# A fused projection and quantized feed-forward kernel: two unused products at the start, moved conversions and zeros, a split last output

### What does this kernel compute?

```python
def cond(x, mapping, W, b, lora_As, lora_Bs):        # 512 -> 512
    A, Bm = lora_As[mapping], lora_Bs[mapping]       # one adapter of rank 16 a batch
    return einsum('bti,oi->bto', x, W) + b + einsum('btr,bro->bto', einsum('bti,bir->btr', x, A), Bm) * 2.0

def ffn(y, ...):                                     # 512 -> 1376 -> 512, 4-bit weights
    w_gu = sc[g_idx] * (wq - (zq[g_idx] + 1))        # gate and up, groups of 128 rows
    gate, up = split(einsum('bsh,hf->bsf', y, w_gu), 1376)
    return einsum('bsf,fh->bsh', silu(gate) * up, w_down)   # w_down likewise

out = x + ffn(cond(x, ...))                          # x is (128, 32, 512) float32
```

### Which lines change?

Six edits. (1) TensorE first runs two products from x's first quarter into a bank that nothing reads before it is written again. (2) x's first quarter is rounded by VectorE, ahead of its work on adapter rows, in place of ScalarE. (3) The first three tiles of gate-up weights are converted by ScalarE, after it takes the adapters and ahead of its branch, in place of GpSimd. (4) VectorE prepares the second set of gate-up zeros after both maskings of ranks. (5) The last tile's down products stand in another order. (6) The last output bank is scaled and stored in two halves of 256 tokens.

```diff
+C_WEIGHT = C_ONES + 2                # a column of BIAS among the constants
+OUT_PARTS = [(j, slice(0, TOKENS)) for j in OUT_ORDER[:-1]] + [(LAST_BANK, tokens) for tokens in HALVES]
...
@@ SyncE
-            for i, j in enumerate(OUT_ORDER):
+            for i, (j, tokens) in enumerate(OUT_PARTS):
                 sp.wait_ge(out_made, i + 1)
-                sp.dma_start(outT[j * P:(j + 1) * P, :], x_in[:, j, :]).then_inc(out_stored, 16)
+                sp.dma_start(outT[j * P:(j + 1) * P, tokens], x_in[:, j, tokens]).then_inc(out_stored, 16)
...
@@ GpSimd
             make_ratios()
-            for m in range(PREPARED):
-                gate_up_weights(m)
...
@@ ScalarE
-            for k in range(KT):
+            w_high(0)
+            for k in range(1, KT):
                 x_high(k)
                 w_high(k)
+            def first_weights(m):
+                act.wait_ge(gu_summed, m + 1)
+                act.activation(gu_w[:, m, :], gu_sum[:, m, :].bitcast(U8), ACT.Identity, bias=weight_bias
+                               ).then_inc(first_gu_made, 1)
+
             for g in range(LG):
                 take_adapters(g)
             act.wait_ge(columns_loaded, 16)
+            for m in range(PREPARED):
+                first_weights(m)
...
@@ VectorE
+            def first_x_high():
+                dve.wait_ge(x_loaded[0], 16)
+                dve.tensor_copy(x_hi[:, 0, :], x_in[:, 0, :]).then_inc(first_x_hi_made, 1)
...
+            first_x_high()
             adapter_rows()
...
             prepare_down_zeros(0)
-            prepare_gate_up_zeros(1)
             ranks_masked(0)
             sum_gate_up(2)
             ranks_masked(1)
+            prepare_gate_up_zeros(1)
...
-                    for j in OUT_ORDER:
+                    for j, tokens in OUT_PARTS:
                         dve.wait_ge(down_filled[j], FT)
-                        dve.scalar_tensor_tensor(x_in[:, j, :], down_ps[:, j, :], s_d[:, j, D_GROUPS - 1:],
-                                                 x_in[:, j, :], ALU.mult, ALU.add).then_inc(out_made, 1)
+                        dve.scalar_tensor_tensor(x_in[:, j, tokens], down_ps[:, j, tokens], s_d[:, j, D_GROUPS - 1:],
+                                                 x_in[:, j, tokens], ALU.mult, ALU.add).then_inc(out_made, 1)
...
@@ TensorE
+            pe.wait_ge(x_loaded[0], 16)
+            for _ in range(2):
+                pe.matmul(gu_ps[:, 0, 0:LN], x_in[:, 0, 0:P], x_in[:, 0, 0:LN], start=True, stop=True)
+
             cond_high(0)
             cond_low(0)
...
                     down(m - 1, FIRST_HALF)
-                    down_high(m, 0)
+                    for j in FIRST_HALF:
+                        down_high(m, j)
+                    for j in FIRST_HALF:
+                        down_low(m, j)
                     down(m - 1, (1,))
-                    down_low(m, 0)
-                    down(m, (3,))
+                    down(m, (1,))
                     down(m - 1, (2,))
-                    down(m, SECOND_HALF)
+                    down(m, (2,))
```

More of the change, by code:

```diff
@@ L61 @@
 C_ONES = 0
-C_BIAS = C_ONES + 2
+C_WEIGHT = C_ONES + 2
+C_BIAS = C_WEIGHT + 1
 C_GU = C_BIAS + KT
@@ L85 @@
 LAST_BANK = OUT_ORDER[-1]
+HALVES = (slice(0, TOKENS // 2), slice(TOKENS // 2, TOKENS))
+OUT_PARTS = [(j, slice(0, TOKENS)) for j in OUT_ORDER[:-1]] + [(LAST_BANK, tokens) for tokens in HALVES]
 SCALAR_ONLY = range(0, 6)
@@ L151, in adaln_ffn @@
         ones = columns_sb[:, C_ONES:C_ONES + 2]
+        weight_bias = columns_sb[:, C_WEIGHT:C_WEIGHT + 1]
         bias_col = columns_sb[:, C_BIAS:C_BIAS + KT]
@@ L182, in adaln_ffn @@
         x_hi_made, x_lo_made, wc_hi_made = sem("x_hi_made"), sem("x_lo_made"), sem("wc_hi_made")
-        wc_lo_made = sem("wc_lo_made")
+        wc_lo_made, first_x_hi_made = sem("wc_lo_made"), sem("first_x_hi_made")
         a_turned, a_made = sem("a_turned"), sem("a_made")
@@ L186, in adaln_ffn @@
         cond_filled, y_hi_made, y_lo_made = sem("cond_filled"), sem("y_hi_made"), sem("y_lo_made")
-        gu_summed, gu_made = sem("gu_summed"), sem("gu_made")
+        gu_summed, gu_made, first_gu_made = sem("gu_summed"), sem("gu_made"), sem("first_gu_made")
         d_summed, d_made = sem("d_summed"), sem("d_made")
@@ L214, in in_both_forms, with gu_made_of, x_hi_of @@
                 run(False)
+        def gu_made_of(m):
+            return (first_gu_made, m + 1) if m < PREPARED else (gu_made, m + 1 - PREPARED)
+        def x_hi_of(k):
+            return (x_hi_made, k) if k else (first_x_hi_made, 1)
         def gu_bank(m, half):
@@ L292, in _ @@
             load_q_d_tail()
-            for i, j in enumerate(OUT_ORDER):
+            for i, (j, tokens) in enumerate(OUT_PARTS):
                 sp.wait_ge(out_made, i + 1)
-                sp.dma_start(outT[j * P:(j + 1) * P, :], x_in[:, j, :]).then_inc(out_stored, 16)
-            sp.wait_ge(out_stored, 16 * KT)
+                sp.dma_start(outT[j * P:(j + 1) * P, tokens], x_in[:, j, tokens]).then_inc(out_stored, 16)
+            sp.wait_ge(out_stored, 16 * len(OUT_PARTS))
         @block.gpsimd
@@ L494, in form @@
                     y_high(KT - 1)
-                    act.wait_ge(gu_made, PREPARED)
+                    act.wait_ge(first_gu_made, PREPARED)
                     for m in range(FT):
@@ L516, in settle @@
                 dve.wait_ge(dve_step, steps[0])
+            def first_x_high():
+                dve.wait_ge(x_loaded[0], 16)
+                dve.tensor_copy(x_hi[:, 0, :], x_in[:, 0, :]).then_inc(first_x_hi_made, 1)
             def x_low(k):
-                dve.wait_ge(x_hi_made, k + 1)
+                dve.wait_ge(*x_hi_of(k))
                 dve.tensor_tensor(x_lo[:, k, :], x_in[:, k, :], x_hi[:, k, :].bitcast(F32),
@@ L614, in sum_gate_up @@
                 if m >= SUM_SLOTS:
-                    dve.wait_ge(gu_made, m - SUM_SLOTS + 1)
+                    dve.wait_ge(*gu_made_of(m - SUM_SLOTS))
                 dve.tensor_tensor(gu_sum[:, m % SUM_SLOTS, 0:n].rearrange("p (g n) -> p g n", g=GU_GROUPS),
@@ L791, in form @@
                     dve.wait_ge(general_done, FT)
-                    dve.tensor_tensor(x_in[:], x_in[:], down_ps, ALU.add).then_inc(out_made, KT)
+                    dve.tensor_tensor(x_in[:], x_in[:], down_ps, ALU.add).then_inc(out_made, len(OUT_PARTS))
             in_both_forms(dve, form)
@@ L812, in cond_high @@
             def cond_high(k):
-                cond_part(k, wc_hi, x_hi, (wc_hi_made, k + 1), (x_hi_made, k + 1))
+                cond_part(k, wc_hi, x_hi, (wc_hi_made, k + 1), x_hi_of(k))
                 cond_part(k, wc_hi, x_lo, (wc_hi_made, k + 1), (x_lo_made, k + 1))
             def cond_low(k):
-                cond_part(k, wc_lo, x_hi, (wc_lo_made, k + 1), (x_hi_made, k + 1))
+                cond_part(k, wc_lo, x_hi, (wc_lo_made, k + 1), x_hi_of(k))
             def turn_adapters(g):
@@ L862, in gate_up @@
                     if g == 0:
-                        pe.wait_ge(gu_made, m + 1)
+                        pe.wait_ge(*gu_made_of(m))
                     if m == 0:
@@ L1018 @@
     columns = np.ones((P, COLUMNS), np.float32)
+    columns[:, C_WEIGHT] = BIAS
     columns[:, C_BIAS:C_BIAS + KT] = tile_order(a["L0_cond_b"], 0).reshape(KT, P).T
```

### Where does the old version spend its time?

The page is one execution under the profiler, slowest core; times in us unless marked ns, Lnnn a source line. Parts: engine busy times, 40 slices in busy tenths (PEclk is TensorE's granted clock), DMA queues, the critical chain, the costliest instruction groups (busy, mean ns, idle before and its releaser), DMA issues.

```text
span 95.2 us, 1220 instructions; the slowest of 8 cores (94.2 to 95.2 us)
## 1 busy us (share of the span) xinstructions
PE 84.6 (89%) x354; PEld 65.7 (69%) x354; DVE 73.3 (77%) x145; ACT 59.6 (63%) x96; POOL 44.1 (46%) x54
## 2 busy tenths in 40 slices
PE   0049999999799999999999999999999999999930
PEld 0037788878388777778787787868878887768810
DVE  0250887499757997999989998999999877799570
ACT  0451633400077878878879789796978778688200
POOL 1077324044310208995837659474773827248000
PEclk9999999999999999999999999999999999999996
DMA  2979999739997000000000000000000000000064
GB/s 15 297 139 313 273 280 271 214 93 189 214 245 172 0 3 7 0 0 0 0 3 0 0 7 0 0 0 0 0 0 0 3 0 7 0 0 3 0 259 182
DMA packets 4711, 7.60 MB, mean 80 GB/s; under 512 B 1024, under 2 KB 2272, under 8 KB 4704
## 3 DMA queue, kind: packets, MB, share of 16 engines
q1 hardware_dynamic: 3520, 5.35, 21.9%
q10 hardware_dynamic: 864, 1.12, 4.1%
q0 software_dynamic: 320, 1.05, 3.9%
HBM read 6.46 MB, written 1.05 MB: 79 GB/s over the span
## 4 chain that ended last, share of the span: by engine, by line
PE 67%; DMA 15%; DVE 8%; SPq 4%; issue 2%; DVEq 0%
PE psum L873 22%; PE psum L876 21%; DMA q_gu_sb<-q_gu 15%; PE psum L898 10%; PE psum L890 10%; PE psum L851 3%; DVE x_in L736 3%; DVE gu_sum L616 2%; SPq L274 2%; DVE q_gu_sb L600 1%; DVE ranks L630 1%; SPq L248 1%; DVE zw_gu L559 0%; DVE z_gu_sb L565 0%; SPq L253 0%
## 5 line engine op out<-in xcount | busy, mean ns | idle before, releaser
L873 PE MATMUL psum<-y_hi,gu_w 128*128 128x512 f32 (+1 forms) x88 | 35.8, 407 | 0.0
L876 PE MATMUL psum<-y_lo,gu_w 128*128 128x512 f32 (+1 forms) x88 | 34.7, 394 | 0.0
L669 DVE TENSOR_SCALAR psum<-psum,ratios 128x512 f32<-128x512 f32 (+1 forms) x31 | 22.9, 756 | 3.0 <-PE psum L876 2.6
L438 ACT ACTIVATE psum<-psum,ratios 128x512 f32<-128x512 f32 (+1 forms) x33 | 21.4, 668 | 3.7 <-PE psum L876 3.6
L457 ACT ACTIVATE psum<-psum,ratios 128x512 f32<-128x512 f32 x34 | 20.5, 661 | 2.5 <-PE psum L898 2.5
L873 PEld LDWEIGHTS psum<-y_hi,gu_w 128*128 128x128 f32 (+1 forms) x88 | 16.3, 185 | 6.7 <-ACT psum L438 1.2
L876 PEld LDWEIGHTS psum<-y_lo,gu_w 128*128 128x128 f32 (+1 forms) x88 | 16.4, 186 | 3.3
L325 POOL TENSOR_SCALAR gu_w<-gu_sum 128x1024 fp32r<-128x1024 uint8 (+1 forms) x11 | 11.4, 1037 | 15.6 <-DVE gu_sum L616 15.5
L890 PE MATMUL psum<-x_hi,d_w 128*128 128x512 f32 (+1 forms) x44 | 17.2, 395 | 0.0
L898 PE MATMUL psum<-x_lo,d_w 128*128 128x512 f32 (+1 forms) x44 | 17.2, 395 | 0.0
L333 POOL TENSOR_SCALAR d_w<-d_sum 128x512 fp32r<-128x512 uint8 (+1 forms) x11 | 7.0, 632 | 14.3 <-DVE d_sum L624 14.2
(11 more groups left out here) (57 smaller groups left out, 87.3 us busy)
## 6 DMA issues: line engine op xcount, KB each, us to landing
x_in<-xT SPq DMA_DIRECT2D x4, 256.0 KB, 7.5
wc_in<-wcT ACTq DMA_DIRECT2D x4, 256.0 KB, 8.1
outT<-x_in SPq DMA_DIRECT2D x4, 256.0 KB, 2.3
q_gu_sb<-q_gu SPq DMA_DIRECT2D x4, 192.0 KB, 8.6
q_gu_sb<-q_gu SPq DMA_DIRECT2D x2, 304.0 KB, 5.6
q_d_sb<-q_d SPq DMA_DIRECT2D x2, 224.0 KB, 4.9
zw_gu<-z_gu SPq DMA_DIRECT2D x1, 256.0 KB, 13.9
zw_gu<-z_gu SPq DMA_DIRECT2D x1, 192.0 KB, 13.1
```

The source lines that it names most:

```text
L438: act.activation(gu_ps[0:n, bank, :], gu_ps[0:n, bank, :], ACT.Copy, scale=r_gu[0:n, m, 0, g:g + 1]).then_inc(gu_passed[bank], 1)
L669: dve.tensor_scalar(gu_ps[0:n, bank, :], gu_ps[0:n, bank, :], r_gu[0:n, m, 1, g:g + 1], None, ALU.mult).then_inc(gu_passed[bank], 1)
L873: pe.matmul(out, w, y_hi[:, g, :], start=(g == 0), stop=False, skip_group_check=(g > 0))
L876: pe.matmul(out, w, y_lo[:, g, :], start=False, stop=True, skip_group_check=(g > 0)).then_inc(gu_filled[bank], 1)
```

### How fast was the old version?

| what | value |
|---|---|
| median of 3 runs | 97.67 us (97.31 to 97.68) |
| the profiled execution's own time | 97.25 us |
| its span on the slowest core (6) | 95.2 us; all cores 94.2 to 95.2 |
| busy in the span | PE 84.6 us, DVE 73.3, ACT 59.6, POOL 44.1 |
| granted TensorE clock, mean | 0.990 on core 6 |
| first gather of adapter rows issued | 5.09 us (landing 9.2 us later) |
| adapter rows turned by TensorE | from 15.78 us |
| last output product ends | 91.4 us |

### What happened to the run time?

The edit saved 1.2% of the run time.

| | before | after |
|---|---|---|
| median, 4 runs each | 97.58 us (97.31 to 97.68) | 96.34 us (96.14 to 96.81) |
| ratio | | 0.9884, 95% interval 0.9841 to 0.9927 |
| profiled execution, own time | 97.25 us | 96.81 us, the longest of its four |
| its span, slowest core | 95.2 us (core 6) | 94.6 us (core 4) |
| its spans, mean of eight cores | 94.7 us | 93.5 us |

What follows compares the result with a forecast made beforehand. The prediction took TensorE's unbroken stretch to the last product as the bound; 1.0 us at the front, 0.1 from unused products and 0.2 at the end sum to 1.3 us, so 96.4 us, range 95.8 to 97.4.

Steps and rivals of the forecast that it cites:

- What bounds the kernel: TensorE, from 28.2 us to the last product: never idle, so gain comes only from that stretch's start and what follows it.
- VectorE's chain to the second masking of ranks was the gate: Front: the masking, finished at 25.68 us, releases the adapter products at 25.73; it should end near 24.45, 1.23 us earlier.
- Which edit lifts it: Front: moving the second gate-up zeros (22.94 to 24.17 us on VectorE) behind the masking ends it 1.23 us earlier.
- ScalarE's new work fits: ScalarE, third tile: conversion 1.1 us, first y_hi about 25.4 us, asked for about 26.9; 0.1 us off for tighter fit.
- The unused products, 0.1 us counted: TensorE's start: about 1.7 us of products may bring the fast rate forward; 0 to 0.3 us gain, 0.1 put in.
- The new end, 0.2 us counted: Last output step, 0.75 us, cut in two: half the last store's bytes, one more 0.35 us issue; gain 0.1 to 0.3.
- The 1.0 us: Gain at the front: 1.1 us kept, less 0.1 for the tighter fit.
- The feared slower case: Start: x late, VectorE's rounding delays gathers up to 1.5 us, TensorE waits, ScalarE delays y_hi: 98.2 us; slower 0.10.

### Why the prediction of 96.4 us was right in its sum and wrong in its terms

The measured outcome: 97.58 to 96.34 us, ratio 0.9884 (0.9841 to 0.9927), inside the predicted 95.8 to 97.4 us. The main cause is that the first three weight conversions left GpSimd, where they had held up two instructions of VectorE by 1.44 us on the way to the masking that TensorE waits for. With that edit alone the kernel took 0.9899 of the time before (0.9854 to 0.9944).

**What bounds the kernel: right.** The prediction said that TensorE works without a break from the adapter products to the last product, so that only the start of that stretch and what follows it count. From the first gate-up product to the end of the last output product took 63.60 us before and 63.57 us after, in the mean of eight cores. The first gate-up product came 1.10 us earlier (27.47 to 26.37 us) and the mean span shrank by 1.17 us.

**That VectorE's chain to the second masking of ranks was the gate: right.** From the first rank product to the first gate-up product took 7.61 us before and 6.87 us after. 6.87 us was also measured with the conversions alone moved, and with both moves, so it is TensorE's own pace. The gate cost 0.74 us in the mean, 0.12 to 1.10 us over the cores, and 1.09 us on the slowest core, from which the prediction read. The rest of the 1.10 us, 0.36 us, came with an earlier first rank product and is discussed below.

**Which edit lifts it: wrong, and this is the step that failed.** The prediction took 1.23 us of work on gate-up zeros off the chain, by its move behind the masking, and kept 1.0 of it; the conversions' move it booked only as a risk for ScalarE, 0.1 us of loss. The move of the zeros alone gave a ratio of 0.9996 (0.9979 to 1.0013). The prediction looked at the product that the masking releases and not at the next thing that VectorE owes TensorE, the low part of y. Behind the masking the zeros stood ahead of that, and their first instruction ran beside a conversion of GpSimd, 1.16 us in place of 0.43: on one core VectorE finished them at 26.36 us, needed 1.05 us to pass its branch and start y_lo, and TensorE waited 1.01 us for it.

The move of the conversions, 0.1 us of loss by the prediction, is worth the 1 per cent. In the kernel before, VectorE's second sum of weights and zeros took 1.14 us and an unpacking of down zeros 1.02 us, both begun 0.21 us after a conversion of GpSimd (1.08 and 1.09 us) and ended 0.27 and 0.14 us after it. Without it they take 0.43 and 0.29 us. When GpSimd ran unused conversions of the same form from another tile while ScalarE made the weights, 1.14 and 1.02 us were back, the first gate-up product came at 27.41 us, and the mean span of the cores was 94.66 us, against 94.71 before and 93.78 with the conversions moved and nothing in their place (the times, 97.14 and 96.70 us against one run of 97.11 us of the kernel before, are too few to decide). With the zeros moved alone, the flip of their bits began 0.16 to 0.77 us after a conversion and took 1.16 to 0.55 us, and it ended 0.27 to 0.29 us after it on all eight cores: its end follows GpSimd's, wherever it began.

The profile before held this: the sum appears twice in a row with one shape, at 0.43 and at 1.14 us, and I read neither against GpSimd's rows.

The Trainium skill's page "SBUF — State Buffer", section "Who interferes with whom", says that a VectorE instruction with two SBUF inputs, and `tensor_scalar` in a two-port mode, share a port pair with GpSimd, and that whichever comes second blocks fully. The traces agree that a VectorE instruction that comes second is held: the sum has two SBUF inputs, the unpacking is a `tensor_scalar` (no run shows its mode), and a flip of VectorE that began 0.10 us ahead of a conversion kept its 0.27 us. Blocked fully, that conversion should have been 0.17 us longer, the rest of the flip; it took 1.09 us, against 1.05 for the third one, so the trace bears the rule out for VectorE and only in part for GpSimd.

**ScalarE's new work fits: right.** A conversion takes ScalarE 1.15 us (1.1 predicted). The first y_hi waits for TensorE's adapter product, not for the conversion: 0.92 us of idle ahead of it on core 0 of the kernel after, 1.12 us on core 4.

**The unused products, 0.1 us counted: not to be told from nothing.** The two products of x's first quarter, whose result nothing reads, took 2.08 us (1.7 predicted) and began at 3.5 to 4.0 us. The prediction said that TensorE would then wait for later loads, and it did. Timeline of core 3 of the kernel after, one of the cores on which the fast products came early:

```profile
3.75 2.08 PE L850 MATMUL psum<-x_in 128*128 128x256 f32 x4 [3.75 <-DMA x_in<-xT]
...
6.25 1.76 PE L831 MATMUL psum<-x_hi,wc_hi 128*128 128x512 f32 x4 [0.41 <-ACT wc_hi L424]
...
7.85 1.07 PE L831 MATMUL psum<-x_lo,wc_hi 128*128 128x512 f32 x4
...
8.76 1.07 PE L831 MATMUL psum<-x_hi,wc_lo 128*128 128x512 f32 x4
...
10.86 1.19 PE L831 MATMUL psum<-x_hi,wc_hi 128*128 128x512 f32 x4 [1.04 <-ACT wc_hi L424]
```

Its first twelve products are done 1.04 us before the second quarter of the weights is rounded. On core 6 the slow rate lasted to nearly 10 us all the same. The products came to be 0.23 us apart between 7.7 and 12.7 us on the sixteen cores of the two kernels with the unused products, and between 9.5 and 12.6 us on the 48 cores of the six without; five of the sixteen were ahead of all 48. No effect of this on the first rank product is shown. In the mean that came at 19.50 us after, and at 19.70 us in the kernel after with the conversions and the zeros put back; five kernels without the unused products and the kernel before lie between 19.41 and 19.86 us. So the 0.36 us above is within what the landing of loads scatters, and neither these products nor the rounding on VectorE are shown to give or cost anything. They were not tried alone. Beside the old front, they and the new end together gave a ratio of 0.9997 (0.9975 to 1.0019).

**The new end, 0.2 us counted: not to be told from nothing.** The last output bank is scaled and stored in two halves, and the last tile's products stand in another order. From the last product's end to the end of the span took 3.60 and 3.57 us with the new end and 3.52 to 3.70 us with the old (mean of eight cores, six kernels). The prediction priced the last store by itself. But the stores are one stream. Rates from 88 to 96 us in slices of 0.2 us, kernel before, core 6:

```profile
DMA  0000000000000001899999999999970000000000
GB/s 0 0 0 0 0 0 0 0 0 0 0 0 0 0 0 51 338 379 389 379 379 399 369 348 389 399 348 420 379 277 0 0 0 0 0 0 0 0 0 0
```

and kernel after, core 4:

```profile
DMA  0000000000000069999999999999600000000000
GB/s 0 0 0 0 0 0 0 0 0 0 0 0 0 0 236 399 389 348 389 389 379 369 399 369 348 338 333 353 205 0 0 0 0 0 0 0 0 0 0 0
```

Both move 1.05 MB in about 3 us without a gap; the last half waits behind the others, and the last full slices, with the halves, move 333 to 353 GB/s where those ahead of them move 348 to 399. By these slices only an earlier first store, or a faster stream, could bring the end forward; neither was tried.

So the 1.0 + 0.1 + 0.2 us of the prediction came out, in the means of the cores, as 0.74 from the gate, 0.36 from where the first rank product happened to fall, and 0.05 or less at the end. That the total of 1.3 us met the 1.24 us measured is luck. The 1.0 us was the length of the zeros less small deductions, and the zeros alone gave nothing. What the gate gives back is set by how far TensorE can go ahead, 0.74 us, and not by how much is taken off VectorE's chain (1.44 us by the conversions, 1.23 us more by the zeros); the length of the zeros lay near it by chance. And 0.3 us counted for the start and the end stood in for what is scatter.

**The feared slower case did not come.** It was that x lands late, VectorE's rounding of it holds up the gathers of adapter rows, and TensorE waits for them. x's first quarter was read 3.3 us after its issue on core 4, not 2.1 us (the prediction's figure is the least over x's loads and the output's stores, and is a store's). VectorE rounded it in 0.43 us, and the first gather began at 5.41 us on core 4, 0.3 us later than before on core 6; the adapter rows landed at about 15.4 us (8.4 us, the median of the two, after the second gather's issue at 7.04), before TensorE reached them at 16.8 us.

### What carries over to other kernels?

Compare equal instructions of one engine within a trace: where the same shape takes 0.43 us once and 1.14 us another time, look at what the neighbour on GpSimd was doing before moving work about. Work moved from ahead of one release must be followed to the next thing that the same engine owes, branches included; here a move that made the long stretch start 1.0 us earlier was worth nothing. And halving a last store that joins a stream already at full rate gained nothing that could be measured here.

### What did the runs show of the hardware that was not expected?

- VectorE instructions held by GpSimd: 0.43 to 1.14 us (two uint16 inputs, 128x512), 0.29 to 1.02 us (uint32, 128x256, one input) and 0.43 to 1.16 us (uint32, 128x512), begun 0.16 to 0.35 us after a conversion of GpSimd. The profile shows no wait for it: the instruction begins on time and is long, and it ends 0.14 to 0.29 us after the conversion. GpSimd's own conversions took 1.04 to 1.09 us, and 1.23 us once.
- VectorE's last instruction ahead of its branch and its first behind it lay 1.04 to 1.05 us apart on all eight cores of the kernel after, and of the kernels with both moves and with the zeros alone moved; what that first instruction reads had been ready by then. Between them the program has only the load of the count, from a value that VectorE itself had stored, and the branch on it.
- TensorE's first large products were 0.43 us apart and the later ones 0.23 us, which are its two levels, 1.2 and 2.4 GHz, while the granted clock reads 1.00 in the stretches of both (6 to 8 and 10 to 14 us of cores 3 and 6 of the kernel after). The change came between 7.7 and 12.7 us over the cores of the two kernels that ran 2.08 us of unused products first, and between 9.5 and 12.6 us over those of the six that did not. The Trainium skill's page "TensorE: Matmul & The Clock Gate", section "What's actually happening", says that "the default state is throttled, and activity releases the throttle"; the change from slow to fast under work agrees. That the unused products can bring it forward fits as well, on five cores of sixteen, but no run shows it to be worth time here.
